# A graph layer with dense and edge work on one core: other places for dense steps, scatter buffers, table loads and the z product

## The edit

Five things are changed. Dense steps now follow every packing pass (39 steps in 11 passes, where there were 5). A slot's next load is put four steps behind its store, where it was two. The chunks that are scattered use five buffers, where there were three: the two new ones are the space of `xsT`, free once z of the last chunk is done. The first table load of each group is issued by SP and not by ScalarE, one place earlier in the order. The z product takes the source and destination halves in one matmul of 512 columns. Besides, the loads of the head weights and of U move from SP to ScalarE, SP no longer waits for the lists of edges before its first x load, products of the set-up change places, and the signals of the last blocks but two are raised before the last normalisation.

```diff
-                    free_at.append((done["step"] + 2, places[b][0]))
+                    free_at.append((done["step"] + 4, places[b][0]))
...
     for k in range(11):
         order.append(("K", k))
-        if k % 2:
-            d()
+        d(3 if k < 9 else 6)
...
-                   [("M", g, 9), ("M", g, 10)], [], [("M", g, 11), ("M", g, 12)], [("M", g, 13)], [], [("T", g * GC)]]
+                   [("M", g, 9), ("M", g, 10)], [], [("M", g, 11), ("M", g, 12)], [("M", g, 13), ("T", g * GC)]]
...
+def stages():
+    places, free, last = [], deque(range(XSB)), {}
+    for j in range(CHUNKS - RING):
+        if j == XSB + 2:
+            free.extendleft((XSB + 1, XSB))
+        s = free.popleft()
+        earlier, number = last.get(s, (None, 0))
+        places.append((s, number, earlier))
+        last[s] = (j, number + 1)
+        free.append(s)
+    return places
...
-            sp.dma_start(src_i[:Q, :], src.rearrange("(q c) -> q c", q=Q)).then_inc(i_in, 16)
-            sp.wait_ge(i_in, I_IN)
+            sp.dma_start(src_i[:Q, :], src.rearrange("(q c) -> q c", q=Q)).then_inc(s_in, 16)
...
+                elif it[0] == "T" and it[1] % GC == 0:
+                    load_tables(it[1])
...
+            def bring(j):
+                s, number, earlier = STAGES[j]
+                pool.wait_ge(spill_out[j % RING], 16 * (j // RING + 1))
+                if earlier is not None:
+                    pool.wait_ge(scat_out[s], 64 * number)
+                elif s >= XSB:
+                    pool.wait_ge(z_ps, CHUNKS)
+                pool.dma_start(stage(s).rearrange("p t d -> p (t d)") if s < XSB else xeT[:, s - XSB, :, :].rearrange("p h n -> p (h n)"),
+                               outc[j, :, :]).then_inc(back_in[s], 16)
...
-                    for s in range(2):
+                    for w in range(2):
                         for h in range(HALVES):
-                            for w in range(2):
-                                cols = slice(w * HC, (w + 1) * HC)
-                                mm = pe.matmul(ps[Z_BANK][w * F:(w + 1) * F, s * HC:(s + 1) * HC], U_sb[:, h, :],
-                                               xdT[:, r, h, cols] if s else xsT[i % 2][:, h, cols],
-                                               start=h == 0, stop=h == HALVES - 1)
+                            mm = pe.matmul(ps[Z_BANK][w * F:(w + 1) * F, :], U_sb[:, h, :],
+                                           xsdT(i)[:, :, h, w * HC:(w + 1) * HC], start=h == 0, stop=h == HALVES - 1)
...
-                elif it[0] == "T":
+                elif it[0] == "T" and it[1] % GC:
                     load_tables(it[1])
```

More of the change, by code:

```diff
@@ L168, in schedule @@
     order.append(("D", NBLOCKS, 0))
+    for k in range(done["raised"], NBLOCKS - 2):
+        order.append(("G", k))
     order.append(("V", NBLOCKS - 1))
@@ L174, in schedule @@
         normalise(1, "dve")
-    for k in range(done["raised"], NBLOCKS):
+    for k in range(NBLOCKS - 2, NBLOCKS):
         order.append(("G", k))
@@ L180 @@
 ORDER, PLACES = schedule()
+def stages():
[9 more added lines that the diff above has]
+    return places
+STAGES = stages()
 def y_steps():
@@ L263, in build @@
         XD = sb("XD", [P, RING, CT, D])
-        xdT = sb("xdT", [P, RING, HALVES, CHUNK])
+        xeT = sb("xeT", [P, 2 + RING, HALVES, CHUNK])
         Zst = sb("Zst", [P, RING, 2, HC])
-        xsT = [sb(f"xsT{s}", [P, HALVES, CHUNK]) for s in range(2)]
         prod = sb("prod", [P, 2, HC])
@@ L313, in build @@
         xd_flat = XD[:, :, :, :].rearrange("p r t d -> p (r t d)")
-        xt_flat = xdT[:, :, :, :].rearrange("p r h n -> p (r h n)")
+        xt_flat = xeT[:, 2:2 + RING, :, :].rearrange("p r h n -> p (r h n)")
         zst_flat = Zst[:, :, :, :].rearrange("p r a n -> p (r a n)")
@@ L318, in build, with xsT, xdT, xsdT @@
         EQ = PIECES * PE_
+        def xsT(i):
+            return xeT[:, i % 2, :, :]
+        def xdT(i):
+            return xeT[:, 2 + i % RING, :, :]
+        def xsdT(i):
+            return xeT[:, i % 2:3 + i % RING:2 + i % RING - i % 2, :, :]
         def x_rows(slot):
@@ L321, in x_rows @@
                 return xs[slot][:, :, :]
-            r = 2 * (slot - XSLOTS)
-            return xdT[:, r:r + 2, :, :].rearrange("p r h n -> p (r h n)").rearrange("p (t d) -> p t d", t=BT)
+            r = 2 + 2 * (slot - XSLOTS)
+            return xeT[:, r:r + 2, :, :].rearrange("p r h n -> p (r h n)").rearrange("p (t d) -> p t d", t=BT)
         dst_i = part(xd_flat, 0, EQ + 1, i32)
@@ L362, in build @@
         i_in = sem("i_in")
+        s_in = sem("s_in")
         tail_set = sem("tail_set")
@@ L414, in build @@
         spill_out = [sem(f"spill_out{s}") for s in range(RING)]
-        back_in = [sem(f"back_in{s}") for s in range(XSB)]
-        scat_out = [sem(f"scat_out{s}") for s in range(XSB)]
+        back_in = [sem(f"back_in{s}") for s in range(XSB + 2)]
+        scat_out = [sem(f"scat_out{s}") for s in range(XSB + 2)]
         scat_last = sem("scat_last")
@@ L420, in build @@
         CONSTS = 19
-        I_IN = 16 * 3
+        I_IN = 16 * 2
         PACKED = 11
@@ L476, in raise_count, with load_tables @@
                 sp.sem_inc(dense_done, 1)
+            def load_tables(i):
+                par = i % 2
+                sp.wait_ge(tab_out, TAB_OUT[i // GC])
+                free(sp, agg_done, i - 1)
+                for a, rows in ((1, BC[par][:, 0, :]), (0, Ac[par][:, :]), (2, BC[par][:, 1, :])):
+                    for w in range(2):
+                        cols = slice(i * CHUNK + w * HC, i * CHUNK + (w + 1) * HC)
+                        sp.dma_start(rows[w * F:(w + 1) * F, :], tab[a, :, cols].unsqueeze(1).to_broadcast([K, R, HC])
+                                     ).then_inc(tab_in[par], 16)
             def spill(i):
@@ L583, in _, with stage @@
                         ).then_inc(xd_in[r], 16)
+            def stage(s):
+                return XS[:, s, :, :] if s < XSB else xeT[:, s - XSB, :, :].rearrange("p h (a d) -> p (h a) d", d=D)
+            def bring(j):
[7 more added lines that the diff above has]
+                               outc[j, :, :]).then_inc(back_in[s], 16)
             pool.wait_ge(t_ps, T["E", CHUNKS - 1, 3] + 1)
@@ L588, in _ @@
             for i in range(CHUNKS):
[L589 to L595, removed]
                 if i == 0:
@@ L601, in _ @@
                 if i < KEEP:
-                    pool.wait_ge(back_in[s], 16 * (i // XSB + 1))
+                    s, number, _ = STAGES[i]
+                    pool.wait_ge(back_in[s], 16 * (number + 1))
                 else:
@@ L609, in _ @@
                     t = i * CT + u
-                    rows = XS[:, s, u, :] if i < KEEP else XD[:, i % RING, u, :]
+                    rows = stage(s)[:, u, :] if i < KEEP else XD[:, i % RING, u, :]
                     pool.indirect_dma_start(
@@ L614, in _ @@
                         ).then_inc(scat_out[s] if i < KEEP else scat_last, 16)
-            for s in range(XSB):
-                pool.wait_ge(scat_out[s], 64 * len(range(s, KEEP, XSB)))
+            for s in range(XSB + 2):
+                pool.wait_ge(scat_out[s], 64 * sum(1 for j in range(KEEP) if STAGES[j][0] == s))
             pool.wait_ge(scat_last, 64 * RING)
@@ L626, in _ @@
                 mm.then_inc(w_pe, 1)
+            pe.wait_ge(w_act, 2)
+            for a in range(HALVES):
+                for b in range(HALVES):
+                    mm = pe.matmul(ps[4 + a][:, 0:D], DtD[:, b, a * P:(a + 1) * P], D_sb[:, b, :],
+                                   start=b == 0, stop=b == HALVES - 1)
+                mm.then_inc(w_pe, 1)
             pe.wait_ge(u_in, 16 * HALVES)
@@ L631, in _ @@
             tr.then_inc(w_pe, 1)
+            pe.wait_ge(w_dve, 15)
             pe.wait_ge(w_act, 4)
[L633 to L638, removed]
             for h in range(HALVES):
@@ L710, in edge_gradient @@
                     for h in range(HALVES):
-                        pe.matmul(ps[Y_BANK[y % NY]][:, u * D:(u + 1) * D], xdT[:, i % RING, h, cols], Mh[:, h, :],
+                        pe.matmul(ps[Y_BANK[y % NY]][:, u * D:(u + 1) * D], xdT(i)[:, h, cols], Mh[:, h, :],
                                   start=u + h == 0, stop=False)
@@ L791, in _ @@
         def _(act):
-            act.wait_ge(w_dve, 2)
-            act.activation(hw[:, :], hw[:, :], ACT.Exp, bias=hwm[:, :], accum_out=hws[:, :]).then_inc(w_act, 1)
+            act.dma_start(hw[:, :], head_w.rearrange("(a k) -> a k", a=1).to_broadcast([P, K])).then_inc(h_in, 16)
+            for h in range(HALVES):
+                act.dma_start(U_sb[:, h, :].rearrange("p (k r) -> p k r", k=K),
+                              U[:, h * P:(h + 1) * P, :].rearrange("k p r -> p k r")).then_inc(u_in, 16)
             for a in range(HALVES):
@@ L796, in _ @@
                 act.activation(DtD[:, a, :], ps[4 + a][:, 0:D], ACT.Copy).then_inc(w_act, 1)
-            act.wait_ge(w_pe, 3)
+            act.wait_ge(w_dve, 2)
```

(9 more changed lines are left out.)

## The computation

```python
ZU = jnp.einsum('nd,kdr->knr', Z, U)          # K=4 heads, R=16
zs = ZU[:, src, :]; zd = ZU[:, dst, :]
logits = (zs * zd).sum(-1) / scale
# softmax of the logits over the edges of each destination -> alpha
agg = segment_sum(alpha[..., None] * zs, dst)
w = jax.nn.softmax(head_w)
ssa = jnp.einsum('k,knr,kdr->nd', w, agg, U)
Z_half = (1.0 - C) * Z + C * ssa
DZ = Z_half @ Dmat.T
residual = Z_half - DZ @ Dmat
grad_step = Z_half + ETA * (residual @ Dmat)
h = jax.nn.relu(grad_step - ETA * LAM)
out = layernorm(x + h)
```

## The kernel as it stood

| | |
|---|---|
| median of 3 runs | 1497.36 us (1491.49 to 1503.63) |
| profiled execution | 1491.26 us, span 1489.5 us, mean granted TensorE clock 0.966 |
| TensorE matmuls (PE) busy | 1363.8 us, 92% |
| VectorE (DVE) busy | 1046.1 us, 70% |
| ScalarE (ACT) busy | 915.9 us, 61% |
| GpSimd (POOL) busy | 637.6 us, 43% |
| PE busy from 0 to 40 and from 40 to 80 us | 23.14 and 20.57 us |
| PE busy from 300 to 900 us | 578.03 us |
| PE busy from 1150 to 1440, from 1440 to 1490 us | 290.00 and 16.32 us |
| VectorE in a dense step | residual 690 ns, two statistics of 402 ns, two aggregates of 161 ns |
| DMA traffic | 344.18 MB, mean 231 GB/s |

### Profiler output for the unedited kernel

One profiled execution on the slowest core, in us unless ns is written; L12 is line 12 of the kernel. 1 busy time (PEld: TensorE's weight loads), 2 busy tenths in 40 slices (PEclk: granted clock), 3 DMA queues, 4 the chain that ended last, 5 costly groups with the idle time before them and its releaser, 6 DMA issues.

```text
span 1489.5 us, 25053 instructions
## 1 busy us (share of the span) xinstructions
PE 1363.8 (92%) x8036; PEld 1144.5 (77%) x8036; DVE 1046.1 (70%) x3446; ACT 915.9 (61%) x1867; POOL 637.6 (43%) x667
## 2 busy tenths in 40 slices
PE   6499989999999998998999999998779999999991
PEld 4388878778787787887877878787567888888880
DVE  6575567777877677676786777868667777777771
ACT  1067665756667566666665666656356777777771
POOL 5447632434344343443444444414433343334476
PEclk9699999999999999999999999999899999999995
DMA  4058655667576575666657657567677889889896
GB/s 177 1 199 278 235 204 176 217 210 236 199 235 221 189 236 185 226 224 213 227 181 255 222 173 248 193 219 249 246 273 280 275 306 305 274 282 301 301 350 222
DMA packets 93678, 344.18 MB, mean 231 GB/s; under 512 B 16876, under 2 KB 39491, under 8 KB 68503
## 3 DMA queue, kind: packets, MB, share of 16 engines
q1 hardware_dynamic: 39714, 228.76, 43.9%
q0 software_dynamic: 33840, 94.54, 19.7%
q10 hardware_dynamic: 19992, 19.27, 3.9%
HBM read 195.69 MB, written 149.84 MB: 232 GB/s over the span
## 4 chain that ended last, share of the span: by engine, by line
PE 74%; DVE 10%; DMA 4%; ACTq 3%; issue 3%; ACT 3%; POOL 2%; SPq 1%; POOLq 0%; DVEq 0%
PE bank L668 39%; PE bank L658 10%; PE bank L711 8%; PE bank L693 5%; PE bank L684 5%; ACTq L873 3%; PE bank L718 3%; PE bank L701 2%; DMA tab<-ABC 2%; POOL out L611 2%; DVE part_sum L1149 1%; DVE stats L1030 1%; DMA BC<-tab 1%; PE bank L756 1%; DVE xs L1025 1%
## 5 line engine op out<-in xcount | busy, mean ns | idle before, releaser
L668 PE MATMUL bank<-Md,xT 128*128 128x256 f32 x3136 | 757.8, 385 | 33.0 <-ACT xT L807 29.8
L668 PEld LDWEIGHTS bank<-Md,xT 128*128 128x128 f32 x3136 | 574.6, 193 | 100.5 <-ACT xT L807 33.1
L807 ACT ACTIVATE xT<-bank 128x512 f32<-128x512 f32 x392 | 232.1, 592 | 282.4 <-PE bank L658 175.9
L820 ACT ACTIVATE xs<-xs,nmr,rstd 128x256 f32<-128x256 f32 x624 | 360.1, 593 | 34.8 <-DVE nmr L1049 34.7
L580 POOL DMA_INDIRECT XD<-in_x,dst_idx x196 | 186.3, 951 | 433.9 <-DMA outc<-XD 386.0
L1025 DVE SCALAR_TENSOR_TENSOR xs<-bank,xs 128x512 f32<-128x512 f32 x312 | 215.4, 690 | 206.2 <-PE bank L668 205.7
L573 POOL DMA_INDIRECT XS<-in_x,src_idx x196 | 196.0, 1000 | 112.2 <-issue 56.1
L1030 DVE BATCH_NORM_STATS2 stats<-xs 128x6 f32<-128x256 f32 x624 | 224.6, 402 | 0.0
L658 PE MATMUL bank<-ident,xs 128*128 128x128 f32 x1248 | 192.5, 278 | 0.8 <-DVE Md L942 0.5
L611 POOL DMA_INDIRECT out<-XS,out_idx x156 | 155.6, 998 | 83.0 <-issue 77.4
L711 PE MATMUL bank<-Mh,xdT 128*128 128x256 f32 x784 | 185.5, 381 | 0.0
(11 more groups left out here) (175 smaller groups left out, 1348.8 us busy)
## 6 DMA issues: line engine op xcount, KB each, us to landing
xs<-in_x SPq DMA_DIRECT2D x78, 1024.0 KB, 7.9
out<-xs SPq DMA_DIRECT2D x78, 1024.0 KB, 4.6
xdT<-in_x SPq DMA_DIRECT2D x20, 1024.0 KB, 6.6
outc<-XD SPq DMA_DIRECT2D x39, 512.0 KB, 6.9
XS<-outc POOLq DMA_DIRECT2D x39, 512.0 KB, 7.7
out<-xdT SPq DMA_DIRECT2D x19, 1024.0 KB, 9.4
BC<-tab ACTq DMA_DIRECT2D x196, 64.0 KB
Ac<-tab ACTq DMA_DIRECT2D x98, 64.0 KB
```

What stands on the lines that cost most here:

```text
L668: mm = pe.matmul(ps[Y_BANK[y % NY]][:, u * D:(u + 1) * D], xT[n % XT][:, u, h, :], Md[:, h, :], start=h == 0, stop=h == HALVES - 1)
L807: act.activation(xT[n % XT][:, :, :, :].rearrange("p u h n -> p (u h n)"), ps[T_BANK[t % NT]][:, :], ACT.Copy).then_inc(t_sb, 1)
L820: act.activation(v, v, ACT.Identity, bias=nmr[par][:, t:t + 1], scale=rstd[par][:, t:t + 1]).then_inc(normed, 1)
```

## A guess before measuring

The prediction took TensorE to bound the kernel almost everywhere, with z its largest term. It summed 1497 + 55 - 15 - 27 - 10 = 1500 us, no change, with a range from 1448 to 1530 us.

## Timing with the edit

Faster: a run takes 3.0% less time than it did.

The changed kernel takes 1448.55 us (median of 4 runs, 1447.46 to 1454.88) against 1500.49 us before (4 runs, 1491.49 to 1504.86): a ratio of 0.9703, 95% interval 0.9651 to 0.9756, faster by 3%. The forecast was 1500 us with a range from 1448 to 1530; it started from 1497, the median of three of the four runs before. Some runs of a kernel are slower as a whole; the ratios leave these out and the medians do not, so the two can differ by up to a per cent.

The account below looks back on a forecast made before the run.

Parts of the forecast that it names:

- z, forecast +55 us: z product in the chunk stage: issuing one column half after the other takes 3.0 us per chunk, not 1.9; +55 us over 49 chunks.
- the seam: In z, where the first column half's instructions end and the second's begin; only the two instructions there were to overlap.
- The alternative, about 1445 us: z product: if something other than pairing sets the 114 ns between starts, z costs nothing more; about 1445 us, no separate chance.
- The rest, forecast -52 us: The three gains set against z: packing stage 15 us, tables issued by SP 27 us, five scatter buffers at the end 10 us.
- Tables on SP, forecast -27 us: Tables issued by SP no longer block ScalarE: 27 us counted of TensorE's waits, 29.8 for xT and 13.0 for sums.
- Packing, forecast -15 us: Packing stage: dense steps remove the 24.1 us wait for packing passes, but VectorE becomes the limit there; gain 15 us.
- The end, forecast -10 us: Kernel end: five buffers end GpSimd's wait before chunk returns, last scatters come earlier, TensorE's end sets the time; 10 us.

## Afterwards

### Why the prediction was wrong

The main cause of the gain lies in the chunk stage, from the first to the last z product, which took 882.9 us and takes 850.9. TensorE no longer waits there for xT, the transposed x that ScalarE copies for the dense matmuls (19.0 us before, none after), and its busy time is 12.7 us less, at a granted clock of 1.00 in place of 0.99. Two of the changes make this together: ScalarE no longer issues the first table loads of a group, and with x loads four steps behind a store SP's queue, which now carries those table loads, does not stand in front of loads whose slot is still being stored (475.6 us of such waits before, 0.5 us after). Five scatter buffers let the gain show at the end.

Each of the three parts was put back alone. With the loads back at two steps the kernel took 1497.8 us, 49 us more than the changed one, and TensorE waited 38.5 us for gathers; with the first tables back on ScalarE it took 1468.4 us, and 8.2 us of waits for xT returned; with three scatter buffers it took 1531.0 us. The loads alone in the old kernel brought TensorE's end from 1456.3 to 1429.1 us, and the time did not fall (1504.0 us), because the scatters then ended it.

- **z, forecast +55 us: the step that failed.** It said that of eight 512-column instructions, four for one column half and four for the other, only the two at the seam can overlap. All eight ran in four pairs, one of each half, and z took 1.87 us per chunk as before; with z put back the kernel took 1448.5 us, the same. With the first half issued twice (eight, then four) it took 86 us more: the first four ran alone and the others in pairs, so the pairs are real, but TensorE starts the second half's instructions beside earlier ones of the first. The Trainium skill, page "TensorE: Matmul & The Clock Gate", section "The mechanism", says that matmuls start and end in program order, with no reordering; by it the forecast's seam would hold. Here a second-half instruction started 6 ns after the fifth of the first half, three more of which stand ahead of it in the program; the measurement decides.
- **The alternative, about 1445 us.** The prediction named it for the case that the pairing is not what sets the 114 ns between z's instructions. The time came near it, but not for that reason: the pairing does set them (in the kernel before two instructions start 5 to 7 ns apart, and most pairs 216 ns or less after the pair ahead), and it needs no alternation in the program.
- **The rest, forecast -52 us.** The medians differ by 52 us (1500.5 to 1448.5), and z had no part in it. That the sum fits is luck: undone one at a time, tables (20), packing (21), loads (49, not in the sum) and buffers (82) cost over 170 us together, so they are not separate terms.
- **Tables on SP, forecast -27 us.** Putting them back on ScalarE cost 20 us, so in the changed kernel the size was about right, and so was the reason for xT: ScalarE was held up by issuing these loads, 4.7 us for six of them in the kernel before. But the waits for the sums, which were counted in, rose from 13.0 to 28.6 us. And the step holds only because the loads got out of SP's way. Alone in the old kernel the same move made it 1520.0 us, as SP's waits for stores were then also in front of the tables, and TensorE waited 30.4 us for gathers. The Trainium skill, page "Trainium Kernel Development and Optimization", section "Key Constraints", says that issuing DMAs from several engines only saves the sequencer's issue time, since all run on the same 16 DMA engines. The trace agrees in that the move gave no higher DMA rate (216 GB/s from 300 to 900 us before, 209 with the tables alone on SP). What an engine's queue is waiting for was the other half.
- **The loads, no term at all.** The edit was known and got no price. Waits of SP's queue were in the trace of before, but only TensorE's own waits had been read. Those waits were not by themselves what TensorE lost: with the tables still on ScalarE the move of the loads took the waits for xT from 19.0 to 7.5 us, as ScalarE issued the six table loads in 3.4 us on average in place of 4.7; SP had issued an x load of 1 MB just ahead of them each time, and now does so 6 to 10 us before the tables are written. That this load is the cause was not tried by itself.
- **Packing, forecast -15 us.** With the five early steps put back the kernel took 1470.0 us, 21 us more: the wait for the packing passes (22.3 us) was back, so this was right in mechanism, somewhat small. That VectorE becomes the limit there is not shown: from 40 to 80 us it was busy for 38.2 us, but TensorE for 37.8, and TensorE's matmuls for the dense steps made up 80% of the chain.
- **The end, forecast -10 us.** From TensorE's last instruction to the end it took 33.2 us and takes 23.0: right in size. What was missed is that the buffers do more than that: without them every other gain ends in the scatters. And they take some back: with three buffers TensorE's end was 23 us earlier, since the last table loads then delayed the sums less.

### What to carry to other kernels

Read the waits of the queue that issues the DMAs as well as those of the busy engine: here SP's waits for stores held up the spills and tables behind them, TensorE then waited 38.5 us for gathers, and where the loads stand in the program mattered more (49 us) than which engine issues the first tables (20 us). When one stage is made shorter, check what else ends at the same time; here TensorE's end came 27 us earlier with the loads alone moved, and 56 us earlier with everything but the buffers, and neither made the kernel shorter until the scatters had more buffers. Undo each part alone and do the suspect alone: undoing the move of the loads cost 49 us, and doing it alone gained nothing.

### What the runs showed of the hardware

- Two float32 matmuls of 64 output rows in different column halves run side by side even when they don't alternate in the program: in the changed z pairs start 12 to 15 ns apart and follow each other every 430 ns, the second pair after 480. The records don't name the half of an instruction; that a pair is one of each follows from the kernel that issues one half twice, where the first four of eight ran alone and the starts form one series of eight and one of four. Why the lead was four instructions there wasn't tried.
- Three table loads of 64 KB took 17 to 26 us each on the chain while scatters were issued from five buffers (309 GB/s from 1050 to 1190 us); from three buffers (278 GB/s) one such load of 19 us was on it, and VectorE's waits for them fell from 19.9 to 5.7 us. How that comes about among the DMA engines was not tried; a slower start of the scatters wasn't either.
- The granted clock was 0.98 from 300 to 900 us before, and 0.97 in both kernels that waited for gathers; in the changed kernel, without those gaps, it was 1.00, at the 2.4 GHz level, and also with the tables back on ScalarE, where TensorE waited 8.2 us for xT.
- ScalarE issued six table loads in 3.6 to 5.5 us when SP had issued a load of 1 MB some 2 us earlier (nine times in the kernel before), and in 3.2 to 3.9 us when that load came some 10 us and more earlier (nine times with the loads alone moved). The two have not been separated from what else moved with them.
